# Expert outputs added to memory by an accumulating scatter, without a gather of output rows

## The diff under test

The expert's contribution is scaled by its gate and added to the output row by the scatter itself (`compute_op=ALU.add`), half a granule at a time. The rows are no longer gathered from the output. The scatters of granule n are now issued ahead of the gather of input rows for granule n+2. Every slot of a granule now names a real row: free slots name rows that the expert did not take, with gate zero, so that no row number stands twice in a granule. The list arithmetic on VectorE changes for that.

```diff
@@ lists, on VectorE
-                                       ALU.is_ge))
+                                       ALU.is_gt))
                 step(dve.tensor_reduce(grans_f[:, :], over[:, :, :], AX_X, ALU.add))
+                step(dve.tensor_scalar(grans_f[:, :], grans_f[:, :], 1.0, None, ALU.max))
...
-                step(dve.tensor_tensor(slot[:, :, :], slot[:, :, :], base_n[:, :].unsqueeze(1).broadcast_to([P, NT, EX]), ALU.add))
+                step(dve.tensor_tensor(spare[:, :, :], place_n[:, :, :], slot[:, :, :], ALU.subtract))
+                step(dve.tensor_tensor(spare[:, :, :], spare[:, :, :], cum[:, NT, :].unsqueeze(1).broadcast_to([P, NT, EX]),
+                                       ALU.add))
+                step(dve.tensor_tensor(slot[:, :, :], slot[:, :, :], spare[:, :, :], ALU.subtract))
                 step(dve.tensor_tensor(slot[:, :, :], slot[:, :, :], taken[:, :, :], ALU.mult))
-                step(dve.tensor_scalar(slot_i[:, :, :], slot[:, :, :], -1.0, None, ALU.add))
-                dve.tensor_tensor(part_i[:, 0, :, :], slot_i[:, :, :], seven[:, :, :], ALU.logical_shift_right)
-                step(dve.tensor_tensor(part_i[:, 1, :, :], slot_i[:, :, :], mask[:, :, :], ALU.bitwise_and))
-                step(dve.tensor_copy(part[:, :, :, :], part_i[:, :, :, :]))
+                step(dve.tensor_tensor(slot[:, :, :], slot[:, :, :], spare[:, :, :], ALU.add))
+                tile, row = part[:, 0, :, :], part[:, 1, :, :]
+                step(dve.tensor_scalar(tile, slot[:, :, :], float(TT), None, ALU.is_ge))
+                for j in range(2, NT):
+                    step(dve.scalar_tensor_tensor(out=tile, in0=slot[:, :, :], scalar=float(TT * j), in1=tile,
+                                                  op0=ALU.is_ge, op1=ALU.add))
+                step(dve.scalar_tensor_tensor(out=row, in0=tile, scalar=-float(TT), in1=slot[:, :, :], op0=ALU.mult, op1=ALU.add))
+                step(dve.tensor_tensor(spare[:, :, :], slot[:, :, :], room[:, :].unsqueeze(1).broadcast_to([P, NT, EX]), ALU.is_ge))
...
@@ GpSimd
-                def scatter_y(n, h):
-                    pool.wait_ge(y_added, n * 2 + 4)
-                    hold(h)
-                    for k in range(2):
+                def scatter_y(n, h):
+
+                    pool.tensor_tensor(iy[:, :], idx[:, bass.ds(n * 2, 2)], zero[:, :], ALU.add).then_inc(iy_made, 1)
+                    pool.wait_ge(iy_made, n + 1)
+                    for k in range(2):
+                        pool.wait_ge(y_added, n * 2 + (k + 3))
+                        hold(h + k)
                         pool.indirect_dma_start(out_dram[:, :], rows_at(iy, k), yg[:, k, :], None, bounds_check=N - 1,
-                                                oob_is_err=False).then_inc(put, 16)
+                                                oob_is_err=True, compute_op=ALU.add).then_inc(put, 16)
+
+                def free_yg(n):
+
+                    pool.wait_ge(put, n * 32 + 32)
+                    pool.sem_inc(yg_free, 1)
...
-                pool.memset(xg[:, :, :], 0.0).then_inc(numbered, 1)
-                pool.memset(yg[:, :, :], 0.0).then_inc(numbered, 1)
-                pool.wait_ge(numbered, 14)
                 gather_x(0, 0)
+                gather_x(1, 1)
+                pool.sem_inc(yg_free, 1)
                 pool.wait_ge(stored, LANDED * NT)
-                gather_y(0, 1)
-                gather_x(1, 2)
...
                 def granule(n):
-                    gather_x(n + 2, n * 3 + 3)
-                    scatter_y(n, n * 3 + 4)
-                    gather_y(n + 1, n * 3 + 5)
+                    scatter_y(n, n * 3 + 2)
+                    gather_x(n + 2, n * 3 + 4)
+                    free_yg(n)
@@ VectorE, in the loop
                 def add(n, k):
                     dve.wait_ge(f2_full, n * 2 + (k + 2))
-                    dve.wait_ge(yg_in, n * 32 + 32)
-                    yt = yg[:, k, :].rearrange("p (a c) -> p a c", a=2)
-                    dve.scalar_tensor_tensor(out=yt, in0=f2[:, k, :, 0:384], scalar=gates[:, bass.ds(n * 2 + k, 1)], in1=yt,
-                                             op0=ALU.mult, op1=ALU.add).then_inc(y_added, 1)
+                    dve.wait_ge(yg_free, n + 1)
+                    dve.tensor_scalar(yg[:, k, :].rearrange("p (a c) -> p a c", a=2), f2[:, k, :, 0:384],
+                                      gates[:, bass.ds(n * 2 + k, 1)], None, ALU.mult).then_inc(y_added, 1)
```

More of the change, by code:

```diff
@@ L1278 @@
 LIMITS = N // GN + 1
+FILLED = N - N // TT * TT
 SL = 2 * (TAKEN // GN + EX + 2)
@@ L1300, in experts @@
                 slot = sb3("ex_slot", [P, NT, EX], F32)
-                slot_i = sb3("ex_slot_i", [P, NT, EX], I32)
-                part_i = sb3("ex_part_i", [P, 2, NT, EX], I32)
+                spare = sb3("ex_spare", [P, NT, EX], F32)
+                room = sb3("ex_room", [P, EX], F32)
                 part = sb3("ex_part", [P, 2, NT, EX], F32)
@@ L1337, in experts @@
         base_n = sb("ex_base_n", [P, EX], F32)
-        seven = sb("ex_seven", [P, NT, EX], I32)
-        mask = sb("ex_mask", [P, NT, EX], I32)
+        place_n = sb("ex_place_n", [P, NT, EX], F32)
+        again = sb("ex_again", [TT, 1], F32)
+        unlike = sb("ex_unlike", [TT, 1], F32)
         iota_c = sb("ex_iota_c", [P, SL], F32)
@@ L1415, in experts @@
         stored = sem("ex_stored")
-        sem_names = ("numbered", "prefix_made", "lists_fed", "lists_used", "idx_made", "xg_in", "yg_in", "put", "ix_made",
+        sem_names = ("numbered", "prefix_made", "lists_fed", "lists_used", "idx_made", "xg_in", "yg_free", "put", "ix_made",
                      "iy_made", "held", "xturned", "xhi_made", "xlo_made", "y_added")
-        (numbered, prefix_made, lists_fed, lists_used, idx_made, xg_in, yg_in, put, ix_made, iy_made, held, xturned, xhi_made,
+        (numbered, prefix_made, lists_fed, lists_used, idx_made, xg_in, yg_free, put, ix_made, iy_made, held, xturned, xhi_made,
          xlo_made, y_added) = [sem(f"ex_{name}") for name in sem_names]
@@ L1484, in _ @@
                 pool.iota(limits[:, :, :], [[0, EX], [GN, LIMITS]], base=0, channel_multiplier=0, **opt).then_inc(numbered, 1)
-                pool.iota(seven[:, :, :], [[0, NT], [0, EX]], base=7, channel_multiplier=0).then_inc(numbered, 1)
-                pool.iota(mask[:, :, :], [[0, NT], [0, EX]], base=TT - 1, channel_multiplier=0).then_inc(numbered, 1)
+                pool.iota(place_n[:, :, :], [[P, NT], [0, EX]], base=0, channel_multiplier=1, **opt).then_inc(numbered, 1)
+                pool.iota(again[:, :], [[0, 1]], base=-FILLED, channel_multiplier=1, **opt).then_inc(numbered, 1)
                 pool.iota(iota_c[:, :], [[1, SL]], base=0, channel_multiplier=0, **opt).then_inc(numbered, 1)
@@ L1513, in gather_x @@
                                                 oob_is_err=False).then_inc(xg_in, 16)
-                def gather_y(n, h):
-                    if not (isinstance(n, int) and n == 0):
-                        pool.wait_ge(put, n * 32)
+                def scatter_y(n, h):
                     pool.tensor_tensor(iy[:, :], idx[:, bass.ds(n * 2, 2)], zero[:, :], ALU.add).then_inc(iy_made, 1)
                     pool.wait_ge(iy_made, n + 1)
-                    hold(h)
                     for k in range(2):
-                        pool.indirect_dma_start(yg[:, k, :], None, out_dram[:, :], rows_at(iy, k), bounds_check=N - 1,
-                                                oob_is_err=False).then_inc(yg_in, 16)
-                def scatter_y(n, h):
-                    pool.wait_ge(y_added, n * 2 + 4)
-                    hold(h)
-                    for k in range(2):
+                        pool.wait_ge(y_added, n * 2 + (k + 3))
+                        hold(h + k)
                         pool.indirect_dma_start(out_dram[:, :], rows_at(iy, k), yg[:, k, :], None, bounds_check=N - 1,
-                                                oob_is_err=False).then_inc(put, 16)
+                                                oob_is_err=True, compute_op=ALU.add).then_inc(put, 16)
+                def free_yg(n):
+                    pool.wait_ge(put, n * 32 + 32)
+                    pool.sem_inc(yg_free, 1)
                 for e in range(2):
@@ L1554, in _ @@
                 n = pool.snap(done, min_val=1, max_val=SL // 2 - 2)
-                pool.wait_ge(put, n * 32)
-                pool.wait_ge(yg_in, n * 32 + 32)
                 pool.wait_ge(xg_in, n * 32 + 64)
-                hold(n * 3 + 3)
+                hold(n * 3 + 2)
             @block.scalar
@@ L1720, in _ @@
                     step(dve.tensor_tensor(base[:, e + 1:e + 2], base[:, e:e + 1], grans_f[:, e:e + 1], ALU.add))
-                step(dve.tensor_scalar(base_n[:, :], base[:, 0:EX], float(GN), 1.0, ALU.mult, ALU.add))
+                step(dve.tensor_scalar(base_n[:, :], base[:, 0:EX], 2.0, None, ALU.mult))
+                step(dve.tensor_scalar(room[:, :], grans_f[:, :], float(GN), None, ALU.mult))
```

(11 more changed lines are left out.)

## The computation

```python
logits = xf @ gate_weight.T                      # S = 1250 rows, E = 8 experts
scores = jax.nn.softmax(logits, axis=-1).T
vals, idx = jax.lax.top_k(scores.reshape(-1), k) # k = 2 * S = 2500 pairs (expert, row)
gate = jnp.zeros((E * S,), dtype=x.dtype).at[idx].add(vals).reshape(E, S)
h = jax.nn.gelu(jnp.einsum('sd,edh->esh', xf, w1) + b1[:, None, :], approximate=True)
out = jnp.einsum('esh,ehd->esd', h, w2) + b2[:, None, :]   # d = 768, h = 384
y = jnp.einsum('es,esd->sd', gate, out)
```

## Where the time went without the edit

| | |
|---|---|
| Time, median of 3 | 1899.95 us (1898.31 to 1909.93) |
| Profiled execution: time | 1904.67 us |
| Profiled execution: span | 1903.0 us |
| TensorE busy | 1430.5 us (75%) |
| VectorE busy | 1227.0 us (64%) |
| ScalarE busy | 619.1 us (33%) |
| GpSimd busy | 330.0 us (17%) |
| DMA queue of the indirect DMAs | 7680 packets, 23.07 MB, 3.8% of 16 engines' span |
| Expert loop, first product of the first granule to the last add | 1601.0 to 1885.2 us |

### Profiler output for the unedited kernel

One profiled execution on the slowest core, in us unless ns is written; L12 is line 12 of the kernel. 1 busy time (PEld: TensorE's weight loads), 2 busy tenths in 40 slices (PEclk: granted clock), 3 DMA queues, 4 the chain that ended last, 5 costly groups with the idle time before them and its releaser, 6 DMA issues. The chain is left out here.

```text
span 1903.0 us, 26421 instructions
## 1 busy us (share of the span) xinstructions
PE 1430.5 (75%) x7830; PEld 1254.3 (66%) x7831; DVE 1227.0 (64%) x2278; ACT 619.1 (33%) x931; POOL 330.0 (17%) x308
## 2 busy tenths in 40 slices
PE   2778886519696967999999993899965165777775
PEld 1235661409494966999899893899963155777775
DVE  7887778256999956788788782423315794444442
ACT  2011110212120125887887883312103001233221
POOL 2011111024534000000000001200001202445454
PEclk9557985559897988999999996899986556988888
DMA  5000000544331349712212205712122212434521
GB/s 137 10 17 25 20 24 30 157 131 122 92 108 51 111 117 211 171 47 73 67 46 73 67 20 153 203 49 66 33 60 89 82 49 67 138 109 134 176 94 48
DMA packets 80210, 165.66 MB, mean 87 GB/s; under 512 B 17563, under 2 KB 45237, under 8 KB 78645
## 3 DMA queue, kind: packets, MB, share of 16 engines
q1 hardware_dynamic: 56391, 116.91, 21.7%
q10 hardware_dynamic: 16074, 24.86, 4.6%
q0 software_dynamic: 7680, 23.07, 3.8%
HBM read 127.14 MB, written 52.35 MB: 94 GB/s over the span
## 5 line engine op out<-in xcount | busy, mean ns | idle before, releaser
L1087 PE MATMUL at_acc<-at_h,at_q 125*125 (+1 forms) x2400 | 401.8, 330 | 56.5 <-DVE at_q L1035 45.1
L1087 PEld LDWEIGHTS at_acc<-at_h,at_q 125*125 125x125 f32 x2400 | 394.9, 189 | 63.5 <-issue 59.4
L810 DVE CUSTOM_DVE_ANT_0 pj_junk<-pj_as_bc,far 125x1250 bf16<-125x1250 f32 x120 | 220.3, 1897 | 20.0 <-DMA pj_as_bc<-as_dram 20.0
L1031 DVE TENSOR_TENSOR at_e<-at_e 125x1250 f32<-125x1250 f32 x120 | 174.7, 1456 | 87.2 <-ACT at_e L987 70.0
L1035 DVE SCALAR_TENSOR_TENSOR at_q<-at_e,at_cntt 125x1250 f32<-125x1250 f32 x120 | 175.3, 1461 | 12.9 <-DVE at_e L1031 0.5
L986 ACT ACTIVATE at_e<-at_d_bc,src_score 125x1250 f32<-125x1250 f32 x120 | 162.2, 1352 | 63.7 <-DVE at_q L1035 57.5
L340 PE MATMUL ps_c<-b1h,a1h 125*128 x476 | 140.7, 377 | 36.4 <-DVE b1h L490 23.9
L987 ACT ACTIVATE at_e<-at_d_bc,src_score 125x1250 f32<-125x1250 f32 x120 | 160.4, 1337 | 0.0
L340 PEld LDWEIGHTS ps_c<-b1h,a1h 125*128 x476 | 47.6, 104 | 127.3 <-issue 118.4
L1139 POOL TENSOR_TENSOR mx_w_lo<-mx_w,mx_w_hi 128x768 fp32r<-128x768 f32 x9 | 18.1, 2016 | 594.3 <-ACT mx_w_hi L1187 594.3
L490 DVE TENSOR_SCALAR b1h<-cols,col_t 125x313 f16 x476 | 116.9, 308 | 0.0
(11 more groups left out here) (291 smaller groups left out, 2618.9 us busy)
## 6 DMA issues: line engine op xcount, KB each, us to landing
ex_w<-in_w_dram SPq DMA_DIRECT2D x16, 1152.0 KB, 5.8
at_d_bc<-dd_dram SPq DMA_DIRECT2D x12, 1093.8 KB
h_dram<-pj_ht ACTq DMA_DIRECT2D x30, 337.8 KB
agg_dram<-at_agg SPq DMA_DIRECT2D x12, 840.0 KB
mx_a_in<-agg_dram ACTq DMA_DIRECT2D x30, 336.0 KB
pj_w<-in_W_dram SPq DMA_DIRECT2D x18, 384.0 KB, 5.5
mx_w<-in_W_out_dram SPq DMA_DIRECT2D x18, 384.0 KB, 3.6
at_h<-h_dram SPq DMA_DIRECT2D x2, 3377.5 KB
```

The source lines that it names most:

```text
L810: dve.tensor_tensor_reduce(out=junk[:, j % 2, :], in0=as_bc[:, h % 2, :], in1=far[:, j, :], scale=1.0, scalar=-3e38, op0=ALU.add, op1=ALU.max,
L1031: dve.tensor_tensor(e[:, i % EB, 0, :], e[:, i % EB, 0, :], e[:, i % EB, 1, :], ALU.max).then_inc(greater, 1)
L1087: last = pe.matmul(acc[:, b, o * CH:(o + 1) * CH], q[:, i % QB, j * P:(j + 1) * P], hs, start=(i == 0 and o == 0), stop=(i == NT - 1), ski ...
```

## A guess before measuring

The last stage's 15 granules were taken as the bound, with the input gather setting them after the change. Gains and losses summed to about -2 us, plus 8 us for adding and filled slots: 1906 us, range 1873 to 1940.

## Measured

Change in run time: +3.2%.

The changed kernel takes 1962.8 us (median of 4, 1958.9 to 1966.9), the kernel before 1899.6 us (median of 4): ratio 1.032, 95% interval 1.028 to 1.036. It is slower by 63 us.

What follows compares the result with a forecast made beforehand.

Steps and rivals of the forecast that it cites:

- the mechanism: Expert loop: x gather for granule n+2 stands behind both scatters of granule n; rows land T+9.3 to T+10.5, wanted T+6.5.
- the landing in a granule without a weight split: Input gathers in the expert loop: rows land 9.3 to 10.5 us after the end of a granule's second product.
- the time of a granule once the input gather sets it: Expert loop: about 17.7 us a granule, about 21.5 us where VectorE splits weights.
- a gain of 6 us over the six pairs: Expert loop: a pair of granules costs 39.2 us instead of 40.2, six times, so 6 us won.
- adding and filling: Scatters: 3,840 rows instead of 2,500 and reading the old row add half a microsecond a granule, +8 us.
- The work behind the landing: TensorE in each granule: some 7.7 us of turns and second product after the input rows arrive.
- The granules with a weight split: Expert loop: a scatter issue takes 3.17 us instead of 1.00, the hold before it is longer; about 21.5 us a granule.
- the loss at the end: End of the expert loop: the last three granules lose 2.6 us each, 8 us.
- The list arithmetic: VectorE's list arithmetic gets longer and costs 3 us.
- the dropped memsets: Two memsets go, which saves 2.7 us.
- the end: Very end of the kernel: the output gather's place there goes, winning about 4 us.
- The slower case: Expert loop: each adding scatter holds the queue some 4 us longer, delaying every granule: 1960 us; slower by over 1%: 0.35.

## Review

### Why the prediction was wrong

**The outcome and its main cause.** The change made the kernel 63 us slower because the gather of the input rows for granule n+2 is now issued behind both scatters of granule n, instead of ahead of them, and so lands after TensorE wants it. With that gather put back ahead of the scatters, and all the rest of the change kept, the kernel took 1871.7 us instead of 1962.8. With the late gather alone put into the kernel before, that took 1954.3 us instead of 1899.9. The four together:

| | input gather ahead of the scatters | input gather behind them |
|---|---|---|
| output rows gathered, plain scatter | 1899.6 (the kernel before) | 1954.3 |
| adding scatter, no output gather, filled slots | 1871.7 | 1962.8 (the changed kernel) |

The rest of the change is worth 28 us, its filled slots included; the order costs 54 us in one kernel and 91 us in the other. It also takes away most of what the removed output gather could bring: both gathers wait for the end of the granule, and only the one that lands last counts. In the kernel before with the late input gather, VectorE waited only 9.0 us for output rows, where it had waited 77.3 us.

**What held.** The prediction named the mechanism: the input gather moves behind the scatters, becomes what TensorE waits for, and takes back what the removed output gather gives. It placed the landing in a granule without a weight split at 9.3 to 10.5 us after the end of the second product, and took 10.0 us in its sum; in the trace it is 10.5 to 11.0 us after the start of the add that follows the second product (as from 1719.74 to 1730.26). That the adding itself costs little also held: with plain scatters in the same places and the same rows, so that nothing is summed, the kernel took 1954.1 us, 9 us less.

**The step that failed: the time of a granule once the input gather sets it.** The prediction said 17.7 us for an ordinary granule, 21.5 us for one with a weight split, so a pair at 39.2 us and a gain of 6 us over the six pairs. Measured were 20.7 and 26.7 us, a pair at 47.4 us: 8.2 us a pair, 49 us over six. Over the whole loop, the 14 steps from one granule's last add to the next one's would be 270.6 us by its two figures (8 at 17.7 us and 6 with a weight split at 21.5 us); they took 324.2 us. Of these 53.6 us, 32.2 lie behind the landing of the input rows, 15.6 before the landing in the six steps with a weight split, and 5.8 before the landing in the other eight. The prediction allowed 8 us more for adding and filling.

- *The work behind the landing.* It was taken as 7.7 us of turns and second product, at the speed they had when TensorE had not stood still. It is 10.2 us (1730.26 to 1740.44), and 9.6 to 10.5 us in the other steps. TensorE stops for several microseconds before each turn, and the granted clock is low when it starts again. Stretches of the changed kernel (length, busy us and instructions of each engine, granted clock, DMA share, GB/s):

```profile
core 0: us, PE busy (x) PEld busy (x) DVE busy (x) ACT busy (x) POOL busy (x), PEclk, DMA share, GB/s
...
1704.00:1709.40 5.40, 0.00 (x0) 0.00 (x0) 0.00 (x0) 0.00 (x0) 0.40 (x2) 0.53 0.86 265
1709.40:1711.00 1.60, 1.53 (x7) 1.54 (x8) 0.00 (x0) 0.00 (x0) 0.00 (x0) 0.50 0.00 0
1711.00:1716.00 5.00, 5.00 (x23) 4.97 (x22) 1.06 (x3) 0.87 (x2) 0.00 (x0) 0.65 0.00 0
1716.00:1720.00 4.00, 4.00 (x28) 4.00 (x27) 2.26 (x4) 0.87 (x2) 1.82 (x2) 1.00 0.00 0
```

  The turn runs at 0.50, the lower of the two levels (1.2 GHz), and takes up to 1.54 us; the first half of the second product takes 4.2 to 4.9 us. In the kernel before, these two had 0.66 and 3.39 us at a granted clock of 1.00 (start us, length us):

```profile
1707.14 3.39 PE ln_turn L1908 x18
1710.53 0.65 PE ex_ps L1886 x6
```

  That is 1.9 us a step on average, 26.6 us over the 14. TensorE had stood still from 1700 on; the granted clock fell to 0.50 between 1704.0 and 1704.5, and it was back at 1.00 by 1715, over 5 us after TensorE had started again at 1709.4. The Trainium skill ("TensorE: Matmul & The Clock Gate", "What's actually happening") says that "the default state is throttled, and activity releases the throttle"; the trace agrees, 0.50 after the wait and 1.00 from 1715 on. The kernel before already showed the price: its first product took 8.82 us at a granted clock of 0.71 where TensorE had waited 7.6 us before it, and 6.42 us at 1.00 where it had waited 1.8 us or less. The prediction used the 6.42 us and such speeds throughout.

- *The granules with a weight split.* The landing was put at some 13.8 us after the end of the second product (21.5 - 7.7). It comes at 16.3 to 17.7 us in five of the six. GpSimd is slowed while VectorE subtracts weights (a scatter's issue takes 3.69 us instead of 1.57), which the prediction had counted; what it had not counted is that the weight loads, 2.36 MB, are issued in the same gap (at 1696.79 and 1699.11, the gathers at 1701.77 and 1703.17), so that the gathers meet full DMA engines. The DMA share in 2 us stretches of the changed kernel, columns as above:

```profile
1700.00:1702.00 2.00, 0.00 (x0) 0.00 (x0) 1.19 (x4) 0.37 (x1) 1.37 (x4) 1.00 1.07 402
1702.00:1704.00 2.00, 0.00 (x0) 0.00 (x0) 0.00 (x0) 0.00 (x0) 1.70 (x2) 1.00 1.02 359
1704.00:1706.00 2.00, 0.00 (x0) 0.00 (x0) 0.00 (x0) 0.00 (x0) 0.21 (x1) 0.57 1.10 273
1706.00:1708.00 2.00, 0.00 (x0) 0.00 (x0) 0.00 (x0) 0.00 (x0) 0.00 (x0) 0.50 1.04 373
1708.00:1710.00 2.00, 0.53 (x3) 0.54 (x4) 0.00 (x0) 0.00 (x0) 0.19 (x1) 0.50 0.17 68
```

  The engines are full, at some 270 to 400 GB/s, until 1708, and the input rows land at 1709.35. The sixth such granule has the same delay on GpSimd but no weight load beside it (start us, length us):

```profile
1862.98 1.03 DVE ex_yg L1786
...
1873.10 4.61 DMA ex_xg<-xn_dram,ex_ix
...
1887.58 1.03 DVE ex_yg L1786
```

  Its rows are there after 14.7 us and it takes 24.6 us, where the other five take 26.6 to 27.6 us: by this comparison the weight load costs 2 to 3 us a granule on top of GpSimd's delay. With VectorE's subtractions left out, the kernel took 1947.5 us, 15 us less: GpSimd's delay went, but the weight loads then started some 3 us sooner, and the gather beside them took 8.85 us instead of 6.18. Filling the free slots adds to the same crowd: with free slots out of bounds again the kernel took 1937.5 us, 25 us less. The prediction had 8 us for filling and adding together, where filling alone came to 25 us.

- *The first granule and the last ones.* The prediction priced the loss at the end as three granules of 2.6 us, 8 us in all. They lose some 5 us each, and so does the first one after the entry (1624.58 to 1645.19, 20.6 us instead of 15.0), which it left out. This is no cause of its own: they are ordinary granules, with the low clock behind the landing.

**The other terms.** The list arithmetic costs 4.5 us more (predicted 3), the dropped memsets give 2.5 us (predicted 2.7), the end 2.4 us (predicted 4). They hardly count in the miss.

**The range.** The slower case was named, but with the wrong reason: an adding scatter that holds the queue 4 us longer. Its figure, 1960 us, comes near the measured time by chance; with the adding taken away the kernel is still at 1954.1 us, and the gather behind the scatter lands 4.5 us after its issue instead of 4.6. What put the time there is the late gather itself, at its real size.

What stays open: how much of the 9 us is due to the adding, since only 3.6 us of it lie in the 14 steps of the loop; how the 25 us of the filled slots divide between gathers and scatters, since both were thinned together; and what the weight subtractions cost if the weight loads are moved away as well. None of this was tried.

### What to carry to other kernels

Before a wait is removed, write down for each prefetch on the same issuing engine what it now stands behind: a prefetch placed after an operation that waits for the end of this iteration is no longer a prefetch two iterations ahead, and here that cost 54 to 91 us where the rest of the change gave 28. Price the work behind a new wait at the clock that TensorE has after standing still, not at the clock it had in a steady stretch. And when an iteration grows by waiting, look at what other transfers start in the same gap.

### What the runs showed of the hardware

- An indirect scatter of 128 rows of 3 KB that adds in memory takes 1.6 us of GpSimd's time to issue and 5.6 us to land (medians, with 3.71 and 11.8 at most); the plain one with the same rows 1.05 and 3.1 us. The indirect DMAs' share of the 16 engines' span is 6.1% against 3.6%, for the same 25.17 MB.
- The extra landing time of the adding scatter is hardly passed on to a gather issued behind it: the median landing of the gather is 4.6 us behind adding scatters and 4.5 us behind plain ones.
- A 128x1 operation of GpSimd takes 2.41 us instead of 0.18 and its scatter issue 3.69 instead of 1.57 us while VectorE runs a subtraction of two tiles of 128x2304; with these subtractions left out no issue of a scatter takes over 1.64 us. The Trainium skill ("GPSIMD Engine Reference", "Specifications") says that GpSimd shares its interfaces to the on-chip memory with VectorE and contends with VectorE's instructions that have two inputs there; the runs agree.
- The input gathers of a granule, with their last issue 4 us behind the second of two weight loads of 1.18 MB each and the DMA engines full, landed 6.2 to 7.5 us after that issue, instead of 4.4 to 4.9 without loads; with VectorE's subtractions left out, again 4 us behind the loads, 8.7 to 9.7 us.
- TensorE's granted clock over the loop, 1600 to 1870 us, is 0.82 in the changed kernel, 0.90 before and 0.93 with the gather ahead of the scatters. In the changed kernel each wait costs 1.9 us on average beyond its own length, in the work that follows it at the lower clock.
